# One-core adjacency attention: x's first half loaded ahead of the first weights, and the prologue's small work reordered

### Which function is being tuned?

```python
# x (16, 1024, 512), adj (16, 1024, 1024), Wq, Wk, Wv (512, 512) and three biases, all float32
h = jnp.maximum(_layernorm(x, axis=-1), 0.0)           # no scale, no shift, eps 1e-5
query = einsum('bnd,od->bno', h, Wq_w) + Wq_b
keyt  = einsum('bnd,od->bno', h, Wk_w) + Wk_b
value = einsum('bnd,od->bno', h, Wv_w) + Wv_b
weight = adj * jnp.exp(einsum('bqd,bkd->bqk', query, keyt))
weight = weight / jnp.sum(weight, axis=2, keepdims=True)
return x + einsum('bqk,bkd->bqd', weight, value)
```

### Which lines change?

All of it lies in the prologue and in the first graph's value stage; the loop over the later graphs is as it was.

- Loads: x's first half is issued first (two parts on each of two queues), then the first weights; Wv and the last weights now go ahead of x's second half.
- The key bias row is made by scaling the rows of Wk on ScalarE, adding the four on GpSimd, and one matmul against ones, where four matmuls against a replicated bias stood.
- The low parts of `M` are written by VectorE straight from PSUM; before, ScalarE copied `M` and GpSimd subtracted.
- The fold of the first half's variances follows one weight product of the second set, not four. The second half's statistics are folded inside the value products of tiles 0 and 1, not among the weight products, and GpSimd's six row additions go ahead of its second `first_normalisation`.
- VectorE does all four low parts of Wv before the first normalisation, and the second half's row statistics after the second tile's `hT_lo`.
- The small query bias matmuls go from behind the fourth value product to behind the eighth.

```diff
-    WV_BANK = (0, 2, 0, 2)
-    SUM_BANK_0 = 3
-    C_BANK, BIAS_BANK = 1, 2
+    WV_BANK = (0, 1, 3, 0)
+    SUM_BANK_0 = 2
+    BIAS_BANK = 3
+    C_BANK = 1
+    EARLY = 4
...
+            for g in range(2):
+                load_first_x(sp, 0, g)
             load_wk(sp, 0)
             load_wq(sp, 0)
-            for g in range(2):
-                load_first_x(sp, 0, g)
             load_wk(sp, 1)
             load_wq(sp, 1)
-            for g in range(QUADS):
-                load_first_x(sp, 1, g)
             load_wv(sp, 0)
             load_wv(sp, 2)
             for c in range(2, CH):
                 load_wk(sp, c)
                 load_wq(sp, c)
+            for g in range(QUADS):
+                load_first_x(sp, 1, g)
...
+            def add_bq_row(c):
+                pool.wait_ge(bq_rows_ready, c + 1)
+                if c > 1:
+                    pool.wait_ge(wk_bq_ready, c - 1)
+                pool.tensor_tensor(wk_bq, wk_bq, wk_rows[c], ALU.add).then_inc(wk_bq_ready, 1)
             first_normalisation(0)
-            add_bias_rows(1)
+            for c in range(1, CH):
+                add_bq_row(c)
+            for c in range(1, CH):
+                add_bk_row(c)
             first_normalisation(1)
-            add_bias_rows(2)
-            add_bias_rows(3)
-            for e in range(CH):
-                pool.wait_ge(mT_hi_ready, e + 1)
-                pool.tensor_tensor(mT_lo[:, e], mT_full[e], mT_hi[:, e].bitcast(F32), ALU.subtract
-                                   ).then_inc(mT_lo_ready, 1)
...
+            def scaled_wk(c):
+                act.wait_ge(wqk_loaded[c], 32)
+                act.activation(wk_rows[c], wk_in[:, c], ACT.Copy, scale=bq_col[:, c:c + 1]
+                               ).then_inc(bq_rows_ready, 1)
...
+            def weights_lo(e):
+                dve.wait_ge(mT_hi_ready, e + 1)
+                dve.tensor_tensor(mT_lo[:, e].rearrange("q (e p) -> q e p", e=CH),
+                                  o_ps[:, e].rearrange("q (p e) -> q e p", e=CH),
+                                  mT_hi[:, e].rearrange("q (e p) -> q e p", e=CH).bitcast(F32), ALU.subtract
+                                  ).then_inc(mT_lo_ready, 1)
...
             deviations(0, sum_bank, 0)
             variance(0, sum_bank, 0)
+            for e in range(CH):
+                wvT_low(e)
+            dve.wait_ge(rstd_ready, 1)
+            normalise(first_by_vector(0))
+            first_transpose(0)
+            normalise(first_by_vector(1))
+            first_hidden_lo(0)
+            first_transpose(1)
+            normalise(first_by_vector(2))
+            first_hidden_lo(1)
             dve.wait_ge(x_loaded[1], 16 * QUADS)
             row_stats(range(BPH, BLOCKS))
             mean_sums(0, 1)
-            dve.wait_ge(rstd_ready, 1)
...
+            first_transpose(2)
+            normalise(first_by_vector(3))
             deviations(0, sum_bank, 1)
...
+            weights_lo(0)
+            values_lo(0, 0)
             dve.wait_ge(rstd_ready, 2)
+            normalise(first_by_vector(TPH))
+            for i in range(TPH, TILES):
+                first_transpose(i)
+                if i + 1 < TILES:
+                    normalise(first_by_vector(i + 1))
+                else:
+                    values_lo(0, TPH - 1)
+                first_hidden_lo(i)
+                if i in (TPH + 1, TPH + 2):
+                    values_lo(0, i - TPH)
+            for e in range(1, CH):
+                weights_lo(e)
...
+                        if first and i == 1 and c == 1:
+                            fold_variances(0, work[:, SUM_BANK_0], 1)
                     last.then_inc(v_done, 1)
-                    if first and i == 3:
-                        query_terms()
+                    if first and i == 0:
+                        fold_means(0, work[:, SUM_BANK_0], 1)
+                if first:
+                    query_bias()
...
-            weight_product(0, range(2))
+            weight_product(0, range(3))
...
-            weight_product(0, range(2, CH))
-            weight_product(1, range(2))
+            weight_product(0, range(3, CH))
             fold_means(0, sum_bank, 0)
-            weight_product(1, range(2, CH))
+            weight_product(1, range(1))
             fold_variances(0, sum_bank, 0)
...
+            weight_product(1, range(1, CH))
             pe.wait_ge(wv_loaded, 32)
             pe.wait_ge(biasT_ready, 1)
+            for e in range(3):
+                transpose_wv(e)
             weight_product(2, range(2))
...
+            weight_product(3, range(CH))
             pe.wait_ge(wvT_lo_ready, CH)
-            pe.wait_ge(var_ready, HALVES)
+            key_bias_row()
             graph(0, True, first=True)
```

More of the change, by code:

```diff
@@ L133, in adjacency_attention_kernel @@
         wv_in = res
[L134 to L137, removed]
+        wk_bq, wq_bk = e_sb[:, 0], e_sb[:, 1]
+        wk_rows = (wk_bq, prob[:, 2], prob[:, 3], spare[:, :])
+        wq_rows = (wq_bk, prob_sum[:, :], prob[:, 2], prob[:, 3])
         work = ctx.enter_context(nc.psum_tensor("work", [P, 4, BANK], F32))
@@ L157, in adjacency_attention_kernel @@
         wq_bk_ready = sem("wq_bk_ready")
+        wk_bq_ready = sem("wk_bq_ready")
         rstd_ready = sem("rstd_ready")
@@ L174, in adjacency_attention_kernel @@
         bk_rows_ready = sem("bk_rows_ready")
+        bq_rows_ready = sem("bq_rows_ready")
         wvT_hi_ready = sem("wvT_hi_ready")
@@ L183, in adjacency_attention_kernel @@
         pT_hi_ready = sem("pT_hi_ready")
-        bq_rep_ready = sem("bq_rep_ready")
         bq_bk_ready = sem("bq_bk_ready")
@@ L331, in _ @@
                 load_wq(sp, c)
+            for g in range(QUADS):
+                load_first_x(sp, 1, g)
             sp.dma_start(bv_rep[:, :], bv.rearrange("(a d) -> a d", a=1).partition_broadcast(P)
                          ).then_inc(bv_loaded, 16)
-            sp.wait_ge(c_done, 1)
             sp.wait_ge(mT_done, 1)
+            sp.wait_ge(bq_rows_ready, CH)
             sp.wait_ge(bk_rows_ready, CH)
@@ L405, in first_normalisation, with add_bk_row @@
                 shifts(norm_blocks(half))
-            def add_bias_rows(c):
+            def add_bk_row(c):
                 pool.wait_ge(bk_rows_ready, c + 1)
@@ L411, in add_bias_rows @@
                     pool.wait_ge(wq_bk_ready, c - 1)
-                pool.tensor_tensor(wq_bk, bk_rows[0] if c == 1 else wq_bk, bk_rows[c], ALU.add
-                                   ).then_inc(wq_bk_ready, 1)
+                pool.tensor_tensor(wq_bk, wq_bk, wq_rows[c], ALU.add).then_inc(wq_bk_ready, 1)
+            def add_bq_row(c):
[3 more added lines that the diff above has]
+                pool.tensor_tensor(wk_bq, wk_bq, wk_rows[c], ALU.add).then_inc(wk_bq_ready, 1)
             first_normalisation(0)
-            add_bias_rows(1)
+            for c in range(1, CH):
+                add_bq_row(c)
+            for c in range(1, CH):
+                add_bk_row(c)
             first_normalisation(1)
-            add_bias_rows(2)
-            add_bias_rows(3)
-            for e in range(CH):
-                pool.wait_ge(mT_hi_ready, e + 1)
-                pool.tensor_tensor(mT_lo[:, e], mT_full[e], mT_hi[:, e].bitcast(F32), ALU.subtract
-                                   ).then_inc(mT_lo_ready, 1)
             pool.wait_ge(bv_loaded, 16)
@@ L458, in values_hi, with scaled_wq, key_bias_row, query_bias @@
                 act.activation(v_hi[:, i], work[:, V_BANK[i]], ACT.Copy).then_inc(v_hi_ready, 1)
-            def key_bias_rows(c):
+            def scaled_wq(c):
                 act.wait_ge(wqk_loaded[c], 32)
-                act.activation(bk_rows[c].rearrange("q (e p) -> q e p", e=CH),
+                if c > 1:
+                    act.wait_ge(wk_bq_ready, c - 1)
+                act.activation(wq_rows[c].rearrange("q (e p) -> q e p", e=CH),
                                wq_in[:, c].rearrange("q (p e) -> q e p", e=CH), ACT.Copy, scale=bk_col[:, c:c + 1]
                                ).then_inc(bk_rows_ready, 1)
+            def scaled_wk(c):
+                act.wait_ge(wqk_loaded[c], 32)
+                act.activation(wk_rows[c], wk_in[:, c], ACT.Copy, scale=bq_col[:, c:c + 1]
+                               ).then_inc(bq_rows_ready, 1)
             def weights_hi(e):
[L469 to L474, removed]
+                act.wait_ge(mT_done, 1)
+                act.activation(mT_hi[:, e].rearrange("q (e p) -> q e p", e=CH),
+                               o_ps[:, e].rearrange("q (p e) -> q e p", e=CH), ACT.Copy).then_inc(mT_hi_ready, 1)
+            def key_bias_row():
+                act.wait_ge(c_done, 1)
+                for g in range(QUADS):
+                    rows = slice(g * SQ, (g + 1) * SQ)
+                    act.activation(c_block[rows, :], work[rows, C_BANK, g * P:(g + 1) * P], ACT.Copy
+                                   ).then_inc(c_ready, 1)
+            def query_bias():
                 act.wait_ge(a_done, 1)
```

(92 more changed lines are left out.)

### Where does the old version spend its time?

One profiled execution on the slowest core, in us unless ns is written; L12 is line 12 of the kernel. 1 busy time (PEld: TensorE's weight loads), 2 busy tenths in 40 slices (PEclk: granted clock), 3 DMA queues, 4 the chain that ended last, 5 costly groups with the idle time before them and its releaser, 6 DMA issues.

```text
span 2128.4 us, 29313 instructions
## 1 busy us (share of the span) xinstructions
PE 2117.0 (99%) x9311; PEld 1748.9 (82%) x9311; DVE 1646.8 (77%) x3791; ACT 784.5 (37%) x1420; POOL 627.8 (29%) x406
## 2 busy tenths in 40 slices
PE   8999999999999999999999999999999999999999
PEld 6888888888888888888888888888888888888887
DVE  7877787777878768788778877778777787777855
ACT  5242342523325243342433424334252342523321
POOL 3240423404243042431414214042240423304222
PEclk9999999999999999999999999999999999999999
DMA  6333223233232333233331333323333323233211
GB/s 163 65 94 80 66 94 79 79 79 85 80 72 79 93 85 88 51 89 89 84 94 40 103 75 99 79 58 100 66 92 79 69 89 79 79 79 90 69 40 60
DMA packets 214348, 172.08 MB, mean 81 GB/s; under 512 B 7400, under 2 KB 204016, under 8 KB 206192
## 3 DMA queue, kind: packets, MB, share of 16 engines
q1 hardware_dynamic: 213184, 170.69, 31.9%
q10 hardware_dynamic: 1072, 0.53, 0.1%
HBM read 137.63 MB, written 33.55 MB: 80 GB/s over the span
## 4 chain that ended last, share of the span: by engine, by line
PE 97%; DVE 1%; DMA 0%; SPq 0%; ACT 0%; issue 0%; DVEq 0%
PE work L907 22%; PE work L908 22%; PE work L909 22%; PE o_ps L907 11%; PE o_ps L908 11%; PE o_ps L909 11%; DMA xn<-in_x_dram 0%; DVE prob L717 0%; DVE xn L659 0%; DVE hT_lo L723 0%; SPq L246 0%; DVE stats L579 0%; DVE unused L670 0%; DVE res L776 0%; ACT hT_hi L453 0%
## 5 line engine op out<-in xcount | busy, mean ns | idle before, releaser
L809 DVE TENSOR_TENSOR prob<-e_sb,prob 128x512 f32<-128x512 f32 x256 | 223.2, 872 | 267.4 <-ACT e_sb L506 266.1
L907 PE MATMUL work<-hT_hi,uT_hi 128*128 128x512 f32 x1024 | 398.3, 389 | 0.0
L908 PE MATMUL work<-hT_lo,uT_hi 128*128 128x512 f32 x1024 | 398.3, 389 | 0.0
L909 PE MATMUL work<-hT_hi,uT_lo 128*128 128x512 f32 x1024 | 398.3, 389 | 0.0
L907 PE MATMUL o_ps<-v_hi,pT_hi 128*128 128x512 f32 x1024 | 398.3, 389 | 0.0
L908 PE MATMUL o_ps<-v_lo,pT_hi 128*128 128x512 f32 x1024 | 398.3, 389 | 0.0
L909 PE MATMUL o_ps<-v_hi,pT_lo 128*128 128x512 f32 x1024 | 398.3, 389 | 0.0
L375 POOL TENSOR_TENSOR prob_sum<-prob 128x512 f32<-128x512 f32 x32 | 41.5, 1298 | 1034.1 <-DVE prob L809 1034.1
L375 POOL TENSOR_TENSOR prob_sum<-prob_sum,prob 128x512 f32<-128x512 f32 x192 | 263.7, 1373 | 225.5 <-DVE prob L809 225.5
L506 ACT ACTIVATE e_sb<-work,s_col 128x512 f32<-128x512 f32 x256 | 175.6, 686 | 392.1 <-PE work L909 391.5
L747 DVE STREAM_TRANSPOSE prob<-adj_in 128x512 f32<-128x512 f32 x256 | 280.6, 1096 | 0.0
(11 more groups left out here) (97 smaller groups left out, 3045.6 us busy)
## 6 DMA issues: line engine op xcount, KB each, us to landing
adj_in<-in_adj_dram SPq DMA_DIRECT2D x256, 256.0 KB, 4.6
res<-in_x_dram SPq DMA_DIRECT2D x32, 1024.0 KB, 4.8
xn<-in_x_dram SPq DMA_DIRECT2D x126, 256.0 KB, 5.5
out_dram<-res SPq DMA_DIRECT2D x31, 1024.0 KB, 3.9
adj_in<-in_L_gnn_Wk_w_dram SPq DMA_DIRECT2D x4, 256.0 KB, 7.1
adj_in<-in_L_gnn_Wq_w_dram SPq DMA_DIRECT2D x4, 256.0 KB, 7.3
res<-in_L_gnn_Wv_w_dram SPq DMA_DIRECT2D x2, 512.0 KB, 8.0
out_dram<-res SPq DMA_DIRECT2D x4, 256.0 KB, 2.8
```

Of the source, the lines that this page charges most:

```text
L809: dve.tensor_tensor(prob[:, u % RING], e_sb[:, u % 2], prob[:, u % RING], ALU.mult).then_inc(prob_ready, 1)
L907: pe.matmul(out_ps, lhs_hi, rhs_hi, start=first, stop=False)
L908: pe.matmul(out_ps, lhs_hi, rhs_lo, start=False, stop=False)
L909: return pe.matmul(out_ps, lhs_lo, rhs_hi, start=False, stop=last)
```

### How fast was the old version?

| | |
|---|---|
| time, median of 3 runs | 2130.29 us (2130.23 to 2132.03) |
| profiled execution: its own time, its span | 2130.22 us, 2128.4 us |
| TensorE (PE) busy | 2117.0 us, 99% of the span |
| VectorE (DVE) busy | 1646.8 us, 77% |
| ScalarE (ACT) busy | 784.5 us, 37% |
| GpSimd (POOL) busy | 627.8 us, 29% |
| granted TensorE clock | 1.00 |

### What was expected?

TensorE, 99% busy, bounds the kernel, so only the u stage's start counts: 23.5 + 21.8 + 8.5 = 53.8 us, 3.3 sooner, less 0.2 for lost slack. 2130.3 - 3.1 = 2127.2 us, 8 in 10 between 2123.4 and 2130.0.

### Did it help?

About level: a run takes 0.14% more time than it did.

The changed kernel takes 2133.97 us (median of 22 runs, 2133.56 to 2134.61) against 2130.67 us for the kernel before in the same session (22 runs): a ratio of 1.0014, with a 95% interval of 1.0008 to 1.0020. It is slower by 3.3 us, where 3.1 us faster was forecast, and lies 4 us above the upper end of the stated range, 2130.0 us. The profiled execution took 2133.80 us, its span is 2132.0 us.

A forecast was written before the change was run, and what follows sets the result against it.

The forecast's parts named there:

- The path to the end: Whole span: TensorE 99% busy, later graphs unchanged, so only the u stage's start, near 57.1 us, can move; 3.3 us sooner.
- 8.5 us of stalls and small work: Value stage: fold waits, rstd wait, smaller stalls and query bias matmuls add 8.5 us to 21.8 us of value products.
- The wait for the second half's sums behind the first product: Value stage: the fold behind the first value product waits about 3.2 us for VectorE's second-half statistics.
- that for its variances inside the second: Value stage: the variance fold inside the second value product waits about 1.2 us more.
- that for its rstd, ahead of the fifth: Value stage: the second half's rstd, then normalisation and transpose, outlast two products by about 2 us.
- the query bias matmuls: Value stage: these small matmuls, now done inside it, add 1.4 us.
- What was left over: Value stage: smaller stalls beside the folds, the rstd and the query bias matmuls, put at 0.7 us.
- VectorE's first uT_lo: u stage: moves from 61.16 to about 64.5 us, just when the fifth u group needs its bank; 0.2 us off.
- the first value product out at about 23.5 us, 7 us sooner: Ahead of the value stage: earlier x, three bias matmuls off TensorE and statistics off VectorE's path bring it from 30.42 us.
- x did not land at 6.8 us: Loads: x, no longer behind weights, was estimated to land near 6.8 us where it was 9.16.
- The way to the other side: Value stage: folds' stalls and VectorE's queue each cost 2 us more, giving 2131 us; slower overall was given 0.07.

### Why was the prediction wrong?

**The main cause.** The kernel is 3.3 us slower because the change put the second half's layer norm, a chain through four engines, into the stage of the eight value products. TensorE waits for that chain 4.7 us there, and the stage became 3.1 us longer (two waits of 1.57 and 1.06 us that it had before are gone). What should have paid for it, an earlier first value product, didn't come. With that chain taken back out of the stage, and x still loaded ahead of the first weights (only x's second half was put ahead of Wv again, since the chain needs it), the kernel took 2130.67 us, against 2133.97 for the changed one and 2130.86 for the kernel before beside it; of the 3.6 us by which its next stage started sooner than in the changed kernel, 2.9 were won in the stage itself. That next stage, the u stage, is the row of products `M h` that follows the value products. The starts and the span in one profiled execution of each kernel, in us, with the median times:

| kernel | first value product | u stage | between | span | time |
|---|---|---|---|---|---|
| before | 30.42 | 56.93 | 26.5 | 2128.4 | 2130.67 |
| changed | 30.85 | 60.44 | 29.6 | 2132.0 | 2133.97 |
| changed, second half's layer norm out of the stage | 30.16 | 56.83 | 26.7 | 2128.4 | 2130.67 |
| changed, its row statistics alone out | 31.21 | 59.43 | 28.2 | 2131.0 | 2132.29 |
| changed, first weights in front | 28.84 | 58.46 | 29.6 | 2130.1 | 2132.39 |
| changed, first weights in front and statistics out | 29.04 | 58.20 | 29.2 | 2129.8 | 2131.70 |
| changed, 21 warm-up matmuls for 10 | 28.71 | 58.90 | 30.2 | 2130.5 | 2131.95 |
| changed, weights held back until x is there (one run) | 32.81 | 62.39 | 29.6 | 2134.0 | 2135.82 |
| before, x in front of the first weights | 35.20 | 61.73 | 26.5 | 2133.2 | 2134.74 |

The start of a stage is that of its first matmul. The medians come from several sessions, in which the kernel before had 2130.59 to 2131.01 us, and a profiled execution can lie 0.5 us from its kernel's median. In the main the load order moves the first column and the place of the second half's layer norm the third. The two are not independent: in the three kernels whose first value product came sooner than 30 us the granted clock fell to 0.50 inside the stage, with the longer warm-up from 36 to 43 us, with the first weights in front from about 35 to 38, and with these and the statistics out from about 44.5 to 47.5.

**The path to the end was read rightly.** The forecast said that only the start of the u stage can move the time. In all nine traces the span is the u stage's start and 2071.5 to 2071.6 us more. The start moved by 3.5 us and the span by 3.6. (The forecast put the start before at 57.1 us; TensorE's first matmul of it stands at 56.93.)

**The value stage was sized about rightly, in part by luck.** The forecast gave 8.5 us of stalls and small work beside 21.8 us of products; the stage took 29.6, so 7.8 us. The wait for the second half's sums behind the first product was 2.71 us (forecast 3.2), that for its variances inside the second 0.91 (1.2), that for its rstd, ahead of the fifth, 1.11 (2), and the query bias matmuls took 1.03 (1.4): each was smaller than forecast. What was left over, 2.1 us, was taken for 0.7. The size of this chain is seen in when its rstd starts: in the kernel before, GpSimd started it 1.3 us ahead of the first value product,

```profile
29.16 3.29 POOL L354 TENSOR_TENSOR rstd<-var_eps,minus_half 128x16 f32<-128x16 f32 x1 [9.25 <-DVE var_eps L652]
```

and in the changed one in the middle of the stage:

```profile
41.03 2.92 POOL L356 TENSOR_TENSOR rstd<-var_eps,minus_half 128x16 f32<-128x16 f32 x1 [3.06 <-DVE var_eps L669]
```

**VectorE's first uT_lo was no limit.** The forecast had it done just when the fifth u group needs its bank and took 0.2 us off for it; it ended at 71.15 us, and the fifth u group started at 71.42 without a wait.

**The step that failed is "the first value product out at about 23.5 us, 7 us sooner".** It came at 30.85, 0.4 us later than before. Three terms were wrong or missing.

- *TensorE's work ahead of it was not summed.* This work is above all the 16 weight products, which make `M` out of Wk and Wq. With 21 warm-up matmuls in place of 10 (matmuls on ones that keep TensorE at work ahead of the first weights), TensorE took 18.83 us from the first weights (9.88) to the first value product (28.71), at full clock and with next to no gap. Three weight products took 2.96 us there, and the 16 are 15.8 us of it. By this sum, with the first weights at 9.72 us the start could not lie under 28.6, and with weights as early as 5.65, the earliest in any trace, not under 24.5. The forecast saw that TensorE and VectorE were both full ahead of the first value product, but worked the new start out from the landing of x and from VectorE's path alone. That path came out no sooner, for it stood idle for the high part of the transposed Wv, which waits for TensorE in its turn:

```profile
21.94 1.89 DVE L872 TENSOR_TENSOR wvT_lo<-work,wvT_hi 128x512 fp32r<-128x512 f32 x3 [3.71 <-ACT wvT_hi L504]
```

- *The first weights came 3.65 us later and the clock fell.* The warm-up matmuls end at 5.08 us, the weights came at 9.72 where they came at 6.07, and in between the granted clock went to 0.50, which is 1.2 of 2.4 GHz. The first three weight products took 5.25 us for 2.96, and 9.72 + 5.25 - 2.96 + 18.83 = 30.84 us. The Trainium skill (TensorE: Matmul & The Clock Gate, "What's actually happening") says that throttled is the clock's default and activity releases it. This trace agrees: the clock fell to 0.50 with TensorE idle since 5.08 us, and was back at 1.00 by 15 us with TensorE at work since 9.72. The longer warm-up took this term away and the kernel gained 2.0 us.
- *x did not land at 6.8 us.* It landed at 9.43. With the weights held back until x was there, x was still not read before 8.41 us, so that not even x alone came near 6.8. In the five kernels with x in front and weights behind it, x was read between 8.33 and 9.43 us, in the three with the first weights in front between 9.00 and 9.46: x gained about a microsecond at most, and the first weights lost 3.4 us or more (9.44 to 9.88 us against 5.65 to 6.07). The Trainium skill (DMA: Bandwidth & Descriptors, "Issuing engines are not separate DMA queues") says that transfers of all queues run on the same 16 engines and interleave. No run here shows what that costs x: with the weights held back it was read at 8.41 us, inside the 8.33 to 9.43 with the weights behind it. The kernel before with x in front lost 4.2 us, with x only 0.8 us sooner, which is what this exchange is worth.

**The way to the other side** that the forecast named, the folds and VectorE's queue each costing 2 us more, is not what happened: the waits at the folds were shorter than forecast, and the loss beyond the forecast came ahead of the first value product.

**What stays open.** With the first weights in front the first value product came at 28.84 us, 1.6 sooner than before, so the rest of the change did win something ahead of the stage. How the loss divides between the loads and the stage isn't settled to better than a microsecond: the first weights in front won 1.6 us, the statistics moved 1.7, both 2.3, and with both the half clock inside the stage took back most of what is missing. Why the clock fell there, and not in the changed kernel behind as long a wait, isn't known. The first weights in front together with the whole chain out of the stage was not tried.

### What carries over to other kernels?

When work is moved out of a full stretch into the next one, sum each engine's work in both: the stretch can't end before the later of the engines' sums, and a chain that hops over four engines is best kept out of a stage in which a product per tile waits for it. A transfer put in front delays the one that the busiest engine starts on; weigh the two by what waits for each, and look at what that engine does meanwhile: here TensorE, idle for 4.65 us, came back at a granted clock of 0.50. A moved wait is seen by watching it reappear: with the 2.71 us wait behind the first value product gone, the wait ahead of the fifth grew by 1 us.

### What did the runs show of the hardware?

- In the changed kernel the slices from 4 to 8 us, with x's first half among the transfers, show 220 to 260 GB/s, and those from 9 to 14 us, in which weights move, 385 GB/s.
- With the weights held back, the transfers stop between 7.5 and 7.6 us (0 GB/s from 7.6 us on) and VectorE's first instruction on x starts at 8.41 us: 0.8 to 0.9 us lie between the last bytes and their use.
- The clock can fall with TensorE not idle for long at a time: with the first weights in front TensorE waited 0.56 and 1.92 us between 8.6 and 12.5 us, and the granted clock was 0.50 from 15 to 17 us; three weight products took 4.38 us there. With the longer warm-up one wait of 2.71 us came ahead of a fall to 0.50, and with the first weights in front and the statistics out one of 2.10 us; the changed kernel had a wait of 2.71 us too, and that with the statistics alone out one of 2.09, and both stayed at 1.00.
- The clock's record isn't always there: with the second half's layer norm out of the stage, the column reads 1.00 from 9 to 14 us, while three weight products took 5.04 us, close to the 5.25 us that they took in the changed kernel at 0.50 and far from 2.96 at 1.00. Here the durations tell more than the record.
